# The second layer norm's result split by tokens and turned by a transposing DMA instead of by TensorE

## The edit

From batch 2 on, ScalarE and VectorE split xn2 by tokens, two token tiles at a time, into xn2_parts (f16, high and low), and SyncE turns all of it, 128 x 2048 f16 elements, with one transposing DMA into h_t, whose layout now has the token tile ahead of the feature tile. Layer 0 waits for that DMA. Batches 0 and 1 are still turned by TensorE. The wait of VectorE's normalize2 on earlier transposes becomes one on a fixed count. In VectorE's order the lower part of the first half comes ahead of the last relu of layer 1, and that of the second half behind it. The value matmuls and the parts of layer 2 alternate in another order, with the last part of layer 2 in two pieces. SyncE issues the transposing DMA behind the load of x_t, and both now wait for the split.

```diff
--- before.py
+++ after.py
@@ -174,7 +174,8 @@
         xn2 = sb("xn2", [P, NT, D], F32)
 
 
-        h_t = sb("h_t", [P, 2, ND, SEQ], F16)
+        h_t = sb("h_t", [P, 2, NT, ND, P], F16)
+        xn2_parts = sb("xn2_parts", [P, 2, NT, D], F16)
         r0 = sb("r0", [P, 2, NF, SEQ], F16)
         r1 = sb("r1", [P, 2, NF, SEQ], F16)
         y = sb("y", [P, NT, D], F32)
...
@@ -344,6 +352,11 @@
                 flat = norms[i].rearrange("s k -> (s k)").rearrange("(a n) -> a n", a=1)
                 sp.dma_start(norm_wide[:, :, :].rearrange("p s k -> p (s k)"),
                              flat.to_broadcast([P, 2 * SEQ])).then_inc(norm_loaded, 16)
+
+            def turn_h(i):
+
+                sp.dma_start_transpose(h_t[:, :, :, :, :].rearrange("p a t c s -> p (a t c) s"),
+                                       xn2_parts[:, :, :, :].rearrange("p a t d -> p (a t d)")).then_inc(h_moved, 16)
 
             def move_x1(i):
 
@@ -380,15 +393,19 @@
             move_x1(0)
             spread_norm(2, 16)
             load_x(3)
-            def body(n, norm, ahead, coords_count, norm_count):
+            def body(n, norm, ahead, move, coords_count, norm_count):
 
                 if ahead:
                     load_x(n + 3)
                 if norm:
                     spread_norm(n + 2, norm_count)
                     load_keep(n + 2)
+                if move:
+                    sp.wait_ge(xn2_lo_done, n * 2)
                 if ahead:
                     load_x_t(n + 3)
+                if move:
+                    turn_h(n + 1)
                 store_y(n, 0)
                 if norm:
                     store_coords(n + 2)
@@ -410,10 +427,10 @@
                 coords_count = sp.snap(n * 16 + 32)
                 norm_count = sp.snap(n * 16 + 16)
                 move_on(n)
-                body(n, True, True, coords_count, norm_count)
+                body(n, True, True, True, coords_count, norm_count)
             for n in range(BATCHES - 3, BATCHES - 1):
                 move_on(n)
-                body(n, n == BATCHES - 3, False, (n + 2) * 16, (n + 1) * 16)
+                body(n, n == BATCHES - 3, False, True, (n + 2) * 16, (n + 1) * 16)
 
             n = BATCHES - 1
             move_on(n)
...
@@ -678,11 +696,19 @@
                     nc.scalar.activation(probs_hi[:, a:b], probs[:, a:b], ACT.Copy, scale=E_SCALE)\
                         .then_inc(probs_hi_done, 1)
 
-            def h_hi(i):
+            def second_h_hi():
 
                 for c in range(ND):
-                    act.wait_ge(xn2_turned, i * ND + ND + c + 1)
-                    nc.scalar.activation(h_t[:, 0, c, :], mbank[c][:, :], ACT.Copy).then_inc(h_hi_done, 1)
+                    act.wait_ge(xn2_turned, 2 * ND + c + 1)
+                    nc.scalar.activation(h_t[:, 0, :, c, :], tiles_of(mbank[c]), ACT.Copy).then_inc(h_hi_done, 1)
+
+            def xn2_hi(i, pair):
+
+                act.wait_ge(xn2_done, i * NT + 2 * pair + 2)
+                if pair == 0:
+                    act.wait_ge(h_moved, i * 16 - 16)
+                at = slice(2 * pair, 2 * pair + 2)
+                nc.scalar.activation(xn2_parts[:, 0, at, :], xn2[:, at, :], ACT.Copy).then_inc(xn2_hi_done, 1)
 
             def relu_hi(n, use):
 
...
@@ -801,9 +827,11 @@
                     relu_hi(n, NF + m)
                 if ahead:
                     xn1_hi(n + 2)
+                if attention:
+                    xn2_hi(n + 1, 0)
                 relu_hi(n, NF + 7)
                 if attention:
-                    h_hi(n + 1)
+                    xn2_hi(n + 1, 1)
                 if ahead:
                     for t in range(NT):
                         v_hi(n + 2, t)
@@ -1049,24 +1077,34 @@
             def normalize2(i):
                 dve.wait_ge(rstd2_done, i * 1 + 2)
                 dve.wait_ge(part2_done, i * 5 + 10)
-                dve.wait_ge(xn2_turned, i * ND + ND)
+                if isinstance(i, int) and i == 1:
+                    dve.wait_ge(xn2_turned, 2 * ND)
+                else:
+                    dve.wait_ge(xn2_turned, 3 * ND)
                 for t in range(NT):
                     scale2(t)
 
-            def h_lo(i):
+            def second_h_lo():
 
                 for c in range(ND):
-                    dve.wait_ge(h_hi_done, i * ND + ND + c + 1)
-                    nc.vector.tensor_tensor(h_t[:, 1, c, :], mbank[c][:, :], h_t[:, 0, c, :], ALU.subtract)\
-                        .then_inc(h_done, 1)
+                    dve.wait_ge(h_hi_done, 2 * ND + c + 1)
+                    nc.vector.tensor_tensor(h_t[:, 1, :, c, :], tiles_of(mbank[c]), h_t[:, 0, :, c, :], ALU.subtract)\
+                        .then_inc(h_moved, 8)
+
+            def xn2_lo(i, pair):
+
+                dve.wait_ge(xn2_hi_done, i * 2 - 3 + pair)
+                at = slice(2 * pair, 2 * pair + 2)
+                nc.vector.tensor_tensor(xn2_parts[:, 1, at, :], xn2[:, at, :], xn2_parts[:, 0, at, :], ALU.subtract)\
+                    .then_inc(xn2_lo_done, 1)
 
             def first_h_lo(half):
 
-                at = slice(half * HS, half * HS + HS)
+                at = slice(half * HT, half * HT + HT)
                 for c in range(ND):
                     dve.wait_ge(h_hi_done, half * ND + c + 1)
-                    nc.vector.tensor_tensor(h_t[:, 1, c, at], mbank[c][:, at], h_t[:, 0, c, at], ALU.subtract)\
-                        .then_inc(h_done, 1)
+                    nc.vector.tensor_tensor(h_t[:, 1, at, c, :], tiles_of(mbank[c])[:, at, :], h_t[:, 0, at, c, :],
+                                            ALU.subtract).then_inc(h_done, 1)
 
             def first_relu_lo(half, use):
 
...
@@ -1358,11 +1396,13 @@
                 relu_lo(n, NF + 6)
                 if attention:
                     normalize2(n + 1)
+                if attention:
+                    xn2_lo(n + 1, 0)
+                relu_lo(n, NF + 7)
+                if attention:
+                    xn2_lo(n + 1, 1)
                 if ahead:
                     xn1_lo(n + 2)
-                relu_lo(n, NF + 7)
-                if attention:
-                    h_lo(n + 1)
                 finish(n, 0)
                 if ahead:
                     for t in range(NT):
...
@@ -1525,12 +1566,12 @@
                                                 stop=(kt == qt and (a, b) == PASSES[-1]))
                 last.then_inc(attn_summed, 1)
 
-            def turn_xn2(i):
+            def second_turn_xn2():
 
                 for c in range(ND):
                     for t in range(NT):
                         if c == 0:
-                            pe.wait_ge(xn2_done, i * NT + t + 1)
+                            pe.wait_ge(xn2_done, NT + t + 1)
                         last = nc.tensor.transpose(mbank[c][:, t * P:(t + 1) * P], xn2[:, t, c * P:(c + 1) * P],
                                                    ident[:, :])
                     last.then_inc(xn2_turned, 1)
@@ -1541,14 +1582,15 @@
                 if m or weights is w0:
                     pe.wait_ge(bank_free, n * USES + use + 1)
                 for k in range(k_tiles):
-                    if weights is w0 and m == 0:
-                        pe.wait_ge(h_done, n * ND + ND + k + 1)
+                    if weights is w0 and m == 0 and k == 0:
+                        pe.wait_ge(h_moved, n * 16)
                     if weights is w1 and m == 0:
 
                         pe.wait_ge(bank_free, n * USES + max(k, use - FBANKS) + 1 + FBANKS)
                     for part in range(2):
+                        moving = source[:, part, :, k, :] if weights is w0 else source[:, part, k, :]
                         last = nc.tensor.matmul(fbank[use % FBANKS][:, :], weights[:, k, m * P:(m + 1) * P],
-                                                source[:, part, k, :], start=(k == 0 and part == 0),
+                                                moving, start=(k == 0 and part == 0),
                                                 stop=(k == k_tiles - 1 and part == 1))
                 last.then_inc(bank_summed, 1)
 
@@ -1558,7 +1600,7 @@
             def layer1(n, m):
                 hidden(n, NF + m, w1, r0, NF)
 
-            def layer2(n, half, tiles=(0, 1), bank=None):
+            def layer2(n, half, tiles=(0, 1), bank=None, rows=range(NF)):
 
                 use = 2 * NF + half
                 if half == 1 and 0 in tiles:
@@ -1566,7 +1608,7 @@
                 for s in tiles:
                     t = 2 * half + s
                     target = fbank[use % FBANKS] if bank is None else bank
-                    for k in range(NF):
+                    for k in rows:
                         if half == 0 and s == 0:
 
                             pe.wait_ge(bank_free, n * USES + NF + max(k, NF - FBANKS) + 1 + FBANKS)
@@ -1574,7 +1616,7 @@
                             last = nc.tensor.matmul(target[:, s * D:(s + 1) * D],
```

(35 more changed lines are left out.)

## The program it belongs to

```python
def _L0_attn_ref(x, wv, bv, wo, bo, w3d, b3d):     # x (8, 512, 256), 16 heads
    V = (x @ wv.T + bv)
    pos = x @ w3d.T + b3d
    scores = -_pairwise_l2(pos) * scale            # causal, the same for every head
    attn = jax.nn.softmax(scores, axis=-1)
    return (attn @ V) @ wo.T + bo
...
def _L0_ffn_ref(x, k0, k1, k2, s0, s1, s2):        # features 1024, 1024, 256
    h = jnp.concatenate([x, -x], axis=-1)
    h = jax.nn.relu(s0 * _conn_dense(k0, h)) * 2   # _conn_dense: x @ (+1 or -1)
    h = jax.nn.relu(s1 * _conn_dense(k1, h)) * 2
    return s2 * _conn_dense(k2, h)
...
x = x + _L0_attn_ref(_layernorm(x), ...)
x = x + _L0_ffn_ref(_layernorm(x), ...)
```

## The kernel as it stood

| | |
|---|---|
| time, median of 3 runs (lowest, highest) | 431.63 us (429.72, 432.17) |
| the profiled execution: its time, its span | 429.83 us, 428.0 us |
| TensorE busy (matmul) | 414.3 us, 97% |
| VectorE busy | 291.4 us, 68% |
| ScalarE busy | 210.5 us, 49% |
| GpSimd busy | 83.7 us, 20% |
| granted TensorE clock, mean | 0.992 |
| DMA: bytes moved, mean rate | 31.26 MB, 73 GB/s |
| the chain that ended last: TensorE's share | 86% |
| of it layers 0 and 1, layer 2, turning xn2 | 56%, 11%, 2% |

### Its profile

The page is one execution under the profiler, slowest core; times in us unless marked ns, Lnnn a source line. Parts: engine busy times, 40 slices in busy tenths (PEclk is TensorE's granted clock), DMA queues, the critical chain, the costliest instruction groups (busy, mean ns, idle before and its releaser), DMA issues.

```text
span 428.0 us, 7421 instructions
## 1 busy us (share of the span) xinstructions
PE 414.3 (97%) x2596; PEld 254.9 (60%) x2596; DVE 291.4 (68%) x692; ACT 210.5 (49%) x347; POOL 83.7 (20%) x112
## 2 busy tenths in 40 slices
PE   7999998699999999999999999999999999999997
PEld 4668887474457644584456644584456744574446
DVE  6787795758777586858778586867778584635112
ACT  4888386227913485226913486236923387114110
POOL 3653303300223002600223002600223001000000
PEclk9999999889999999999999999999999999999999
DMA  8501615104131324204141143303030130001001
GB/s 251 169 1 37 182 13 167 51 8 141 49 100 49 86 88 103 94 25 148 49 98 49 34 138 87 109 25 122 26 98 0 42 130 2 0 27 74 2 0 49
DMA packets 27565, 31.26 MB, mean 73 GB/s; under 512 B 8977, under 2 KB 23322, under 8 KB 27546
## 3 DMA queue, kind: packets, MB, share of 16 engines
q1 hardware_dynamic: 27522, 31.01, 24.3%
q10 hardware_dynamic: 24, 0.00, 0.0%
HBM read 22.55 MB, written 4.26 MB: 63 GB/s over the span
## 4 chain that ended last, share of the span: by engine, by line
PE 86%; DVE 6%; ACT 3%; issue 2%; DMA 2%; SPq 1%; POOL 0%; DVEq 0%
PE fbank L1550 56%; PE fbank L1574 11%; PE mbank L1523 5%; PE mbank L1418 4%; PE fbank L1483 4%; DMA k_bits<-L_ffn_k_dram 2%; PE mbank L1534 2%; PE fbank L1506 1%; PE mbank L1452 1%; PE fbank L1599 1%; ACT square L597 1%; ACT r L646 1%; DVE sum_xy L944 1%; DVE x_new L1020 0%; DVE probs_lo L968 0%
## 5 line engine op out<-in xcount | busy, mean ns | idle before, releaser
L1550 PE MATMUL fbank<-r,w 128*128 128x512 f16 x896 | 196.5, 379 | 0.0
L1550 PEld LDWEIGHTS fbank<-r,w 128*128 128x128 f16 x896 | 87.6, 98 | 103.2
L691 ACT ACTIVATE r<-fbank 128x512 f16<-128x512 f32 x112 | 66.0, 595 | 138.7 <-PE fbank L1550 138.7
L1097 DVE SCALAR_TENSOR_TENSOR r<-fbank,r 128x512 f16<-128x512 f32 x112 | 76.7, 689 | 56.1 <-ACT r L691 56.1
L1574 PE MATMUL fbank<-w,r 128*128 128x256 f16 x448 | 51.8, 273 | 0.0
L1550 PE MATMUL fbank<-h_t,w 128*128 128x512 f16 x224 | 49.5, 379 | 0.0
L1574 PEld LDWEIGHTS fbank<-w,r 128*128 128x128 f16 x448 | 43.7, 98 | 5.4 <-DVE r L1097 0.2
L479 POOL TENSOR_TENSOR dist<-dist,causal 128x128 f32<-128x128 f32 x28 | 11.9, 455 | 172.6 <-ACT dist L663 172.6
L657 ACT ACTIVATE square<-coords_wide,pos_neg 128x128 f32<-128x128 f32 (+3 forms) x56 | 36.4, 727 | 1.4 <-DMA coords_wide<-coords_dram 1.3
L1550 PEld LDWEIGHTS fbank<-h_t,w 128*128 128x128 f16 x224 | 21.9, 98 | 24.9
L586 ACT ACTIVATE v<-mbank 128x256 f16<-128x256 f32 x30 | 11.5, 385 | 41.0 <-PE mbank L1418 40.8
(11 more groups left out here) (157 smaller groups left out, 456.6 us busy)
## 6 DMA issues: line engine op xcount, KB each, us to landing
coords_wide<-coords_dram SPq DMA_DIRECT2D x7, 768.0 KB, 4.7
x_keep<-L_attn_x_dram SPq DMA_DIRECT2D x8, 512.0 KB, 5.2
x_cur<-x_new SPq DMA_DIRECT2D x8, 512.0 KB, 2.9
out_dram<-y SPq DMA_DIRECT2D x15, 256.0 KB, 2.4
x_in<-L_attn_x_dram SPq DMA_DIRECT2D x7, 512.0 KB, 3.5
x_t<-L_attn_x_turned_dram SPq DMA_DIRECT2D x6, 512.0 KB, 3.3
norm_wide<-norms_dram SPq DMA_DIRECT2D x6, 512.0 KB, 4.4
k_bits<-L_ffn_k_dram SPq DMA_DIRECT2D x3, 512.0 KB, 7.4
```

The source lines that it names most:

```text
L691: nc.scalar.activation(r[:, 0, use % NF, :], fbank[use % FBANKS][:, :], ACT.Relu)\
L1097: nc.vector.scalar_tensor_tensor(out=r[:, 1, use % NF, :], in0=fbank[use % FBANKS][:, :], scalar=0.0, in1=r[:, 0, use % NF, :], op0=ALU.ma ...
L1550: last = nc.tensor.matmul(fbank[use % FBANKS][:, :], weights[:, k, m * P:(m + 1) * P], source[:, part, k, :], start=(k == 0 and part == 0) ...
```

## Timing with the edit

Run time went down by 1.5%.

| | before | after |
|---|---|---|
| time, median (lowest, highest), four runs each | 430.89 us (429.72, 432.17) | 424.57 us (423.43, 424.94) |
| ratio, 95% interval | | 0.9848 (0.981 to 0.9886) |
| profiled execution: time, span | 429.83, 428.0 us | 423.43, 421.6 us |
| TensorE busy | 414.3 us | 407.3 us |
| VectorE, ScalarE busy | 291.4, 210.5 us | 291.4, 210.5 us |

A forecast was written before the change was run, and what follows sets the result against it. TensorE was taken to bound the kernel in every batch. From 431.6 us, 6.0 us of transposes came off and 0.4 us of stalls were added, with the DMA hidden: 426.0 us, range 424.3 to 437.0.

The forecast's parts named there:

- TensorE bounds the kernel, without a gap where the change acts: Every batch: TensorE is busy 97% of the span, and the chain of waits at the change is an unbroken run of matmuls.
- The term of 6.0 us for the transposes: Between layer 1 and layer 2: removing eight f32 transposes in six batches saves 5 x 1.03 + 0.87 = 6.0 us.
- the sum of the prediction: Whole kernel: 431.6 us, less 6.0 us of transposes, plus 0.4 us of stalls, gives 426.0 us.
- A stall of 0 to 0.2 us a batch for the last relu: Layer 2 wants layer 1's last bank at 231.8 us, relu ready near 231.8 us; 0.4 us lost in all.
- The transposing DMA is hidden: Before next layer 0: x_t load 3.3 us plus plain copy 2.9 us, 6.2 us, fits the 7.4 us available.
- The slack of the DMA: Room before layer 0: 7.4 us behind an x_t load, about 5.8 us in the last of six without load.
- a loss by a slower DMA: Before layer 0: DMA landing 10 us from issue makes TensorE stand 17.2 us, kernel 442.8 us; chance of slower 0.27.

## Review

### Why the prediction was right

The main cause: TensorE ran without a gap from batch to batch, and the eight f32 transposes stood in that run. Taking them out shortened it by their own time, because the DMA that replaced them landed before TensorE wanted its data. With the transposes put back on TensorE and everything else of the change kept, the kernel took 429.96 us, 1.0002 (0.9985 to 1.0019) of the kernel before; without them the changed kernel is at 0.987 (0.9849 to 0.989) when timed again, 0.9848 (0.981 to 0.9886) the first time. In the profiled execution with the transposes back about 0.4 us was a DMA that landed late in the last batch; the period of the batches ahead of it rose from 47.63 us to 48.56 us by the transposes alone.

- **TensorE bounds the kernel, without a gap where the change acts.** Right for the stretch of the change, from about 95 us on: the chain of waits there is matmuls alone, before and after. The prologue ahead of it has the other engines in its chain too.
- **The term of 6.0 us for the transposes (five times 1.03 us and 0.87 us).** Right in size. The period of a batch fell from 48.55 to 47.63 us, 0.92 us, which is 1.03 us less a new stall of 0.11 us in layer 2. Behind the prologue the profiled executions differ by 332.8 - 327.4 = 5.4 us, where the sum of the prediction gives 5.6 us.
- **A stall of 0 to 0.2 us a batch for the last relu, 0.4 us in all.** The size per batch was right, 0.11 us in five batches and 0.06 us in the last of the six, about 0.6 us in all and so most of the 0.2 us by which the sum is off; the reason given, one more subtraction ahead of that relu, was mostly wrong. That subtraction runs from 227.52 to 228.20 us, while ScalarE makes the high part of the relu until 228.03 us, so VectorE has to wait for nearly all of that time anyway. The stall comes from layer 2 following layer 1 at once. It shows first at the weight loads, which read the relu: 14 of them are done at 228.63 us, 1.24 us after layer 2 took over at 227.39 us and not 1.5 us, and the relu ends at 228.80 us. The last batch of the kernel before, where no transposes and no subtraction stand between the two, has the stall as well; its weight loads wait 0.16 us, and those of the changed kernel, in a batch with the subtraction, 0.22 us:

```profile
419.69 5.36 PEld L1574 LDWEIGHTS fbank<-w,r 128*128 128x128 f16 x50 [0.16 <-DVE r L1097]
```

```profile
227.01 1.62 PEld L1616 LDWEIGHTS fbank<-w,r 128*128 128x128 f16 x14
...
228.85 3.61 PEld L1616 LDWEIGHTS fbank<-w,r 128*128 128x128 f16 x34 [0.22 <-DVE r L1135]
```

- **The transposing DMA is hidden, priced as a plain copy of 512 KB behind the x_t load, 6.2 us.** Right that it is hidden, but the term was put together wrongly. By itself it takes 4.3 us and not the 2.9 us of the plain copy; behind the load it takes 5.1 us, because the two overlap and don't add up. The two errors nearly cancel, which is luck: it lands 235.1 - 229.56 = 5.5 us after the load's issue, where 3.3 us and 4.3 us one after the other would be 7.6 us. The Trainium skill, page "Advanced Engine Details and Errata", section "X-Bar Transpose (TRN2)", says that transpose DMAs on TRN2 are as fast as regular ones. For this size and shape the trace does not agree: 4.3 us against 2.9 us, issue to landing, both 512 KB from SBUF to SBUF.
- **The slack of the DMA.** 1.9 us in a batch with value matmuls between layer 2's parts and a load ahead of the DMA. In the last of the six the prediction had 5.8 us of room for it and there were 4.9 us: issued at 372.27 us, wanted at about 377.2 us, landed after 4.3 us, so 0.6 us was left.

```profile
372.27 1.85 SPq L358 DMA_TRANSPOSE h_t<-xn_parts  x1
...
377.17 5.13 PE L1592 MATMUL fbank<-h_t,w 128*128 128x512 f16 x23
```

  That is little: in the execution with the transposes back on TensorE this last DMA took 6.0 us, and TensorE waited for it. With the DMA issued twice, the second 3.3 us later and landing 2.6 us later, TensorE waited 4.8 us in all and the kernel took 429.58 us in one execution, about the time before. So a loss by a slower DMA was the right rival to name: one late by some 3 us would have taken the gain back.
- **What the prediction passed over.** It took VectorE's new order as it stood and did not see that the gain hangs on it. With the lower part of xn1 (two subtractions of VectorE, 1.28 us, for the attention two batches on) put back ahead of the last relu of layer 1, TensorE waited 1.15 us a batch, 5.7 us in all, and the kernel took 430.75 us, 1.0016 (1.0001 to 1.003) of the kernel before. The new orders alone in the kernel before brought nothing (0.999, 0.9975 to 1.0006): there the 1.03 us of transposes was also the time in which VectorE caught up. TensorE's new order brought nothing either; with the old one the ratio was 0.9878 (0.9854 to 0.9902).
- **The absolute time.** 426.0 us was forecast and 424.57 us measured. 0.7 us of that is the base, which was 431.63 us by its first three runs and 430.89 us by four. The other 0.7 us lies within the noise of the first comparison, whose interval of 0.981 to 0.9886 is a gain of 4.9 to 8.2 us and holds the 5.6 us of the sum; timed again the ratio of 0.987 is 5.6 us. In the profiled pair about 1 us more lies ahead of the loop, where the clock scattered: it was granted at 0.50 over 84 to 88 us before and at 0.69 after, and another execution of the same changed kernel had 0.50 again and a span 1.6 us longer. Whether the same scatter moved the medians of the first comparison stays open.

### What to carry to other kernels

Work on an engine that runs without a gap is worth its own duration when it is moved to one that idles, if what replaces it lands before the first reader: measure that slack in each kind of batch, also the last, where less work covers it. Taking out a piece also takes away the time in which others caught up; look for what the next piece waits for now, and move everything off its producer that can come later. Here that reordering was worth nothing alone and the whole gain together with the removal.

### What the runs showed of the hardware

- The transposing DMA of 128 x 2048 f16 elements (512 KB) moved in small packets: 40045 against 27565 packets in all, 2080 for each of the six. In the first trace of the changed kernel it took 4.3 us from issue to landing alone, 5.1 us to 5.2 us with a 512 KB load issued 0.4 us ahead of it; the plain copy took 2.9 us. These times scatter: behind the load it took up to 5.9 us in another execution of the same kernel, and one with nothing ahead, in the kernel in which TensorE turned as well, took 6.0 us. Why stays open.
- It occupied its issuing queue for 1.8 us, and for 3.3 to 3.5 us behind that load (4.1 us once in another execution), where a plain DMA took 0.4 to 0.5 us. What comes behind it in program order waits that long; here it was a store with time to spare.
- In the changed kernel it turned 16 blocks of 128 x 128 f16 (two parts, four token tiles, two feature tiles) in 4.3 us, 0.27 us each. TensorE took 0.13 us for each f32 block (1.04 us for eight), and needed half as many, as it turned before the split into two parts. The Trainium skill, page "VectorE: DVE Perf Modes", section "The three transpose paths", gives 1309 ns for one bf16 block of 128 x 128 by DMA; no run here moves a single one.
- The granted TensorE clock scattered between executions of the same code. In 25 executions of the kernel before, those with a mean of 0.992 had a span of 428.6 us on average and those with 0.996 one of 427.5 us.
